# Cross-attention scores with high over low query halves in one stationary block, and each half of a query's drain signalled by itself

## The chip, the cores and the metric

The kernel runs on one core of one Trainium2 chip. The metric is the device time in microseconds (us) of one execution. Before the change it is 1949.59 us, the median of 3 runs (1947.58 to 1950.59). The engines are TensorE (PE; its weight loads are shown as PEld), VectorE (DVE), ScalarE (ACT), GpSimd (POOL) and SyncE (SP, which issues most of the DMAs).

## The reference, cut to what matters

One block of a model: a gated cross-attention and then a gated mixture of 16 experts (top 2), over 4096 tokens of width 512 (2 batches of 2048). The change touches the scores of the cross-attention alone:

```
q = layernorm(x) @ w_q.T + b_q      # 16 heads of 32
k = ctx @ w_k.T + b_k               # 128 keys a batch
scores = einsum('bhqd,bhkd->bhqk', q, k) / sqrt(32)
attn = softmax(scores); out = attn @ v; x = x + tanh(g) * (out @ w_o.T + b_o)
```

All of it is float32. The kernel multiplies in TensorE's faster float32r form and keeps the accuracy by splitting each operand into a high part (the value as float32r keeps it) and a low part (what is left). A product is then high by high, high by low and low by high: three matmuls in one accumulation (`product`, L977 to L984).

## The kernel before, in words

Phase 1 is the attention and the routing, over 8 groups of 512 tokens (4 tiles of 128). Phase 2 is the experts; the diff does not touch it. Groups 0, 1 and 7 are written out, groups 2 to 6 are a loop on each engine.

A group has eight slots, j = 0 to 7. Slot j makes the scores of token tile j % 4 for eight heads (heads 0 to 7 for j below 4, heads 8 to 15 after). The order of the rest is written out by hand in `SLOTS` (L68) and `SIDE` (L80): each slot has one product or context matmul group first, then the transposes of the probabilities of two slots earlier (`turn_probs`), then something small, then the scores, then something small again. Queries of the next group (`query`, four chunks q0 to q3 of 128 rows, four heads each, by 512 tokens) are computed in slots 7 (q0, q1) and, a group later, 0 and 1 (q2, q3). The context products (pv0 to pv3) stand in slots 6, 0, 1 and 2, the output products (O) in slots 3 to 6, the router's block product (lt) in slot 2. The side pieces are VectorE's: x, p and r are layer norms, c and t the routing (t belongs to the group two before, so there is none in groups 0 and 1).

PSUM has banks 0 to 3 for scores (two per slot), 6 and 7 for turned probabilities, and a ring of two work banks (4 and 5). Every use of a ring bank waits in `take` (L986) until the one before it in the same bank is drained. The order of uses is that of `SLOTS`; so q1 waits for q0's drain, pv1 for q2's, pv2 for q3's, lt for pv3's. VectorE and ScalarE take their work strictly in the written order.

The drain of a query chunk is two steps: ScalarE writes the high part with the bias (`query_hi`, L763, signals q_hi), then VectorE writes the low part from the same bank and the high part (`query_lo`, L1502, signals the bank drained). Only then may TensorE fill the bank again. In slot 7 ScalarE does q1 between the two halves of the slot's exponentials. On VectorE each `query_lo` stands ahead of the slot's side pieces, reciprocals and row maxima.

For the scores (`scores`, L1027), the stationary operand is the 128 rows of a query chunk by a tile of 128 tokens, and the moving one is `kbd_h` or `kbd_l`: the keys of the chunk's four heads put block-diagonally, 4 heads by 128 keys = 512 columns, zero outside of a head's own 32 rows. A slot has two chunks and so six matmuls of 512 columns. After the scores VectorE takes row maxima (`row_max`, L1513), ScalarE the exponentials (`exps`, L768, 16 instructions in eight pairs), VectorE reciprocals (L1522), POOL the normalisation (L649), TensorE the transposes, ScalarE takes them (`take_pT`, L781).

Before group 0 a prologue projects the keys, spreads them into `kbd_h` (ScalarE, L846, four copies of 32 partitions by 1024) and `kbd_l` (VectorE, L1454), and computes q0 and q1. In ScalarE's order the four copies stand just ahead of q0's high part (L850), two table loads with two tanh, q1, the high part of w_o (L858), and then slot 0 of group 0 with q2.

Of the kernel before, what the change touches and what calls it, by code (L numbers as in the profile page):

```python
# [18 lines left out]
F32R = mybir.dt.float32r  # L19
I32 = mybir.dt.int32  # L20
U32 = mybir.dt.uint32
ALU = mybir.AluOpType
# [3 lines left out]
P = 128  # L26
# [174 lines left out]
def build(nc, x, ctxT, gx, gf, wqT, bq, wkT, bk, wvT, bv, woT, bo, rwT, rb, w1, b1, w2, b2, out):  # L201
# [4 lines left out]
    with ctx:  # L206
# [16 lines left out]
        with ExitStack() as one:  # L223
# [33 lines left out]
            qT_h = sb("qT_h", [P, DC, GT], F32R)  # L257
            qT_l = sb("qT_l", [P, DC, GT], F32R)
# [229 lines left out]
        def kbd_blocks(kbd, n):  # L488

            return kbd[n * DH:(n + 1) * DH, :].rearrange("p (b c h k) -> p b c h k", b=BATCH, c=DC, h=HQ)[:, :, :, n, :]  # L490
# [242 lines left out]
        def _(act):  # L733
# [28 lines left out]

            def query_hi(w, c):  # L763
                await_filled(act, w, "q", c)
                act.activation(qT_h[:, c, :], wbank(w.bank("q", c)), ACT.Identity,
                               bias=bq_sb[:, c:c + 1]).then_inc(q_hi, 1)
# [78 lines left out]
            for n in range(HQ):  # L845
                ins = act.activation(kbd_blocks(kbd_h, n), k_rows(k_high, n), ACT.Copy)  # L846
            ins.then_inc(kbd_h_ready, 1)
            act.wait_ge(bq_scaled, 1)
            act.wait_ge(first_query_filled, 1)
            act.activation(qT_h[:, 0, :], psum[:, QUERY_BANK, :], ACT.Identity, bias=bq_sb[:, 0:1]).then_inc(q_hi, 1)  # L850
# [125 lines left out]
        def _(pe):  # L976
# [50 lines left out]
            def scores(w, g, j):  # L1027
# [7 lines left out]
                for n in range(2):  # L1035
                    c = 2 * (j // TPG) + n
                    off = (g // GPB) * (DC * HQ * KEYS) + c * HQ * KEYS
                    kh, kl = (k[:, bass.ds(off, HQ * KEYS)] for k in (kbd_h, kbd_l))
                    ins = product(psum[:, 2 * (j % 2) + n, :], [(qT_h[:, c, ts], qT_l[:, c, ts], kh, kl)])
# [383 lines left out]
        def _(dve):  # L1423
# [27 lines left out]
            def spread_k():  # L1451

                for n in range(HQ):
                    ins = dve.tensor_copy(kbd_blocks(kbd_l, n), k_rows(k_low, n))  # L1454
# [46 lines left out]

            def query_lo(w, g, c):  # L1502
                dve.wait_ge(q_hi, DC * g + c + 1)
                dve.scalar_tensor_tensor(out=qT_l[:, c, :], in0=wbank(w.bank("q", c)),
                                         scalar=bq_sb[:, c:c + 1], in1=f32(qT_h[:, c, :]),
                                         op0=ALU.add, op1=ALU.subtract).then_inc(work_drained[w.bank("q", c)], 1)
# [247 lines left out]
            dve.wait_ge(q_hi, 1)  # L1754
            dve.scalar_tensor_tensor(out=qT_l[:, 0, :], in0=psum[:, QUERY_BANK, :], scalar=bq_sb[:, 0:1],
# [208 lines left out]
```

## Time and profile before

| | |
|---|---|
| median of the runs | 1949.59 us |
| the profiled execution's own time | 1949.91 us |
| its span in the profile | 1948.1 us |
| PE busy, of the span | 1836.9 us (94%) |
| DVE busy | 1197.6 us (61%) |
| ACT busy | 1122.8 us (58%) |
| POOL busy | 489.3 us (25%) |

The busy shares are means over two phases with different limits: phase 1 ends near 475 us, phase 2 fills the rest. A matmul's duration in the trace includes its way through the array, and matmuls overlap; how fast they follow one another is read from the starts. A start in the timeline is in us from the start of the span. The loop over groups 2 to 6 repeats every 53.6 us.

### The profile page before, as it was taken

The numbers are of one execution on the slowest core, as the hardware profiler recorded it, in microseconds if no ns is written. First come the engines' busy times: TensorE is split into PE (matmuls) and PEld (weight loads), VectorE is DVE, ScalarE is ACT, GpSimd is POOL, SyncE is SP. The second block draws the span as 40 slices with busy tenths as digits, with TensorE's granted clock in tenths as the row PEclk, the third lists the DMA queues.
The fourth block names the chain that finished last, engine by engine and source line by source line (L and its number), as shares of the span: only waits on it lengthen the run. The fifth ranks groups of instructions, "written<-read, shape, count | busy, mean of one in ns | idle before, by whom it ended". The sixth has DMA issues, their size and how long they took to land.

```text
span 1948.1 us, 30913 instructions
## 1 busy us (share of the span) xinstructions
PE 1836.9 (94%) x9706; PEld 1558.4 (80%) x9707; DVE 1197.6 (61%) x3036; ACT 1122.8 (58%) x2458; POOL 489.3 (25%) x352
## 2 busy tenths in 40 slices
PE   7899999996599999999999999999999999999996
PEld 5677777774487899889888988888888888998895
DVE  7567777767375644774585468566656656448643
ACT  5777777773365544664475457565555555448543
POOL 2434445555303020311033022211303031103301
PEclk9999999997699999999999999999999999999998
DMA  6022222113335241553165144553525253426512
GB/s 232 24 85 87 86 86 76 65 60 147 103 129 147 91 141 65 167 143 110 65 204 151 65 118 163 160 140 135 145 105 148 86 160 98 118 86 189 153 57 27
DMA packets 84086, 225.06 MB, mean 116 GB/s; under 512 B 12673, under 2 KB 13313, under 8 KB 84050
## 3 DMA queue, kind: packets, MB, share of 16 engines
q1 hardware_dynamic: 63138, 181.18, 26.5%
q0 software_dynamic: 20912, 43.42, 10.6%
q8 instruction: 20, 0.33, 0.1%
q14 instruction: 16, 0.13, 0.0%
HBM read 184.04 MB, written 40.52 MB: 115 GB/s over the span
## 4 chain that ended last, share of the span: by engine, by line
PE 84%; ACT 5%; DVE 5%; issue 3%; POOL 1%; DMA 1%; DVEq 0%; SPq 0%; POOLq 0%; ACTq 0%
PE banks L981 15%; PE banks L983 14%; PE banks L982 14%; PE banks L1324 10%; PE banks L1325 10%; PE banks L1326 10%; ACT prob L774 3%; PE banks L1046 2%; PE banks L1278 2%; PE banks L1309 1%; PE banks L1310 1%; PE banks L1058 1%; DVE nmax L1516 1%; DVE y_w L1887 1%; PE banks L1074 1%
## 5 line engine op out<-in xcount | busy, mean ns | idle before, releaser
L1861 DVE TENSOR_TENSOR h_l<-h_f,h_h 128x768 fp32r<-128x768 f32 (+2 forms) x272 | 247.1, 911 | 553.2 <-ACT h_h L938 552.6
L937 ACT ACTIVATE h_f<-banks,b_cur 128x768 f32<-128x768 f32 (+2 forms) x272 | 235.6, 866 | 485.3 <-PE banks L983 484.9
L981 PE MATMUL banks<-xT_h,w_h 128*128 128x384 f32 (+4 forms) x1344 | 445.8, 332 | 10.1 <-issue 9.6
L983 PE MATMUL banks<-xT_h,w_l 128*128 128x384 f32 (+4 forms) x1344 | 444.3, 331 | 0.0
L982 PE MATMUL banks<-xT_l,w_h 128*128 128x384 f32 (+4 forms) x1344 | 443.6, 330 | 0.0
L723 POOL DMA_INDIRECT out_rows<-y_w,tab_cur x80 | 142.3, 1778 | 979.4 <-DVE y_w L1887 964.8
L1324 PE MATMUL banks<-w_h,h_h 128*128 128x512 f32 x896 | 355.0, 396 | 7.2 <-DVE h_l L1861 6.9
L1325 PE MATMUL banks<-w_l,h_h 128*128 128x512 f32 x896 | 351.2, 392 | 0.0
L1326 PE MATMUL banks<-w_h,h_l 128*128 128x512 f32 x896 | 350.0, 391 | 0.0
L981 PEld LDWEIGHTS banks<-xT_h,w_h 128*128 128x128 f32 x1344 | 255.1, 190 | 36.8 <-issue 11.3
L982 PEld LDWEIGHTS banks<-xT_l,w_h 128*128 128x128 f32 x1344 | 255.1, 190 | 17.0
L983 PEld LDWEIGHTS banks<-xT_h,w_l 128*128 128x128 f32 x1344 | 254.9, 190 | 10.4
L927 ACT ACTIVATE w_h<-raw_w 128x512 fp32r<-128x512 f32 x258 | 163.0, 632 | 131.5 <-PE banks L1326 97.2
L938 ACT ACTIVATE h_h<-banks,b_cur 128x768 fp32r<-128x768 f32 (+2 forms) x272 | 233.6, 859 | 0.0
L774 ACT ACTIVATE prob<-banks,nmax 128x128 f32<-128x128 f32 x512 | 180.4, 381 | 46.9 <-DVE nmax L1516 46.9
L1324 PEld LDWEIGHTS banks<-w_h,h_h 128*128 128x128 f32 x896 | 168.7, 188 | 39.4 <-DVE h_l L1861 8.7
L1326 PEld LDWEIGHTS banks<-w_h,h_l 128*128 128x128 f32 x896 | 168.4, 188 | 36.6
L1325 PEld LDWEIGHTS banks<-w_l,h_h 128*128 128x128 f32 x896 | 168.8, 188 | 27.7
L1846 DVE TENSOR_TENSOR w_l<-raw_w,w_h 128x512 fp32r<-128x512 f32 x258 | 176.7, 685 | 8.8 <-ACT w_h L927 8.2
L651 POOL TENSOR_TENSOR prob<-prob,rinv 128x1024 f32<-128x1024 f32 x64 | 121.4, 1898 | 236.7 <-DVE rinv L1524 236.7
L1840 DVE TENSOR_TENSOR w_l<-raw_w,w_h 128x512 fp32r<-128x512 f32 x258 | 176.4, 684 | 0.2 <-ACT w_h L915 0.2
L915 ACT ACTIVATE w_h<-raw_w 128x512 fp32r<-128x512 f32 x258 | 162.9, 631 | 7.3 <-DVEq L1834 7.3
(209 smaller groups left out, 2572.1 us busy)
## 6 DMA issues: line engine op xcount, KB each, us to landing
raw_w<-in_w SPq DMA_DIRECT2D x258, 512.0 KB, 4.1
out_rows<-x SPq DMA_DIRECT2D x33, 256.0 KB, 3.1
xr<-in_x SPq DMA_DIRECT2D x8, 1024.0 KB, 8.1
x_sb<-in_x SPq DMA_DIRECT2D x7, 1024.0 KB, 6.3
xn_rows<-xn SPq DMA_DIRECT2D x28, 256.0 KB, 2.1
b_sb<-in_b SPq DMA_DIRECT2D x16, 256.0 KB, 11.0
xg<-xn_rows,tab_next POOLq DMA_INDIRECT x85, 4.0
xn_rows<-x SPq DMA_DIRECT2D x5, 256.0 KB, 5.2
```

Source lines behind the costliest of these rows:

```text
L774: ins = act.activation(prob[:, j % 2, h, :], psum[:, 2 * (j % 2) + bank, (h % HQ) * KEYS:(h % HQ + 1) * KEYS], ACT.Exp, bias=nmax[:, j % 2 ...
L937: act.activation(h_f[:, u % 2, cols], h_filling(u)[:, cols], ACT.Gelu, bias=bias)
L938: return act.activation(h_h[:, u % 2, cols], h_filling(u)[:, cols], ACT.Gelu, bias=bias)
L981: pe.matmul(dst, ah, bh, start=(i == 0), stop=False)
L982: pe.matmul(dst, ah, bl, start=False, stop=False)
L983: ins = pe.matmul(dst, al, bh, start=False, stop=(i == n - 1))
L1324: pe.matmul(y, hh, wh, start=first, stop=False, skip_group_check=not first)
L1325: pe.matmul(y, hh, wl, start=False, stop=False, skip_group_check=not first)
L1326: ins = pe.matmul(y, hl, wh, start=False, stop=True, skip_group_check=not first)
L1840: dve.tensor_tensor(w1_l[:, n], raw1[:, r, n * D:(n + 1) * D].rearrange("p (c n) -> p c n", c=DC), f32(w1_h[:, n]), ALU.subtract).then_inc ...
L1846: dve.tensor_tensor(w2_l[:, n], raw2[:, r, n * D:(n + 1) * D], f32(w2_h[:, n]), ALU.subtract).then_inc(w2_split, 1)
L1861: return dve.tensor_tensor(h_l[:, u % 2, cols], h_f[:, u % 2, cols], f32(h_h[:, u % 2, cols]), ALU.subtract)
```

## The change

Two heads' high parts (64 rows) stand over the same heads' low parts (64 rows) in one stationary block of 128 rows. One matmul with `kbd_h`, which now has every key block twice (at its own rows and 64 rows on), gives high by high and low by high; one with `kbd_l`, whose other rows are zero, adds high by low. There are two blocks per chunk, each for half of the 512 columns: a slot goes from six matmuls of 512 columns to eight of 256. A query chunk's high part is written by two ScalarE instructions of 64 partitions, its low part by two VectorE instructions of 64 partitions, each waiting for its own half of the high part; the bank counts as drained after the second. In the prologue ScalarE spreads the high keys a second time, between q0 and the table loads.

```
-            qT_h = sb("qT_h", [P, DC, GT], F32R)
-            qT_l = sb("qT_l", [P, DC, GT], F32R)
+            qT = sb("qT_high_over_low", [P, DC, 2, GT], F32R)
...
-        def kbd_blocks(kbd, n):
-
-            return kbd[n * DH:(n + 1) * DH, :].rearrange("p (b c h k) -> p b c h k", b=BATCH, c=DC, h=HQ)[:, :, :, n, :]
+        def kbd_blocks(kbd, n, at):
+
+            return kbd[at * DH:(at + 1) * DH, :].rearrange("p (b c h k) -> p b c h k", b=BATCH, c=DC, h=HQ)[:, :, :, n, :]
+
+        def halves(a):
+
+            return slice(a * (P // 2), (a + 1) * (P // 2))
...
+            def query_high(c, src):
+                for a in range(2):
+                    own = halves(a)
+                    act.activation(qT[own, c, a, :], src[own, :], ACT.Identity, bias=bq_sb[own, c:c + 1])\
+                        .then_inc(q_hi, 1)
+
             def query_hi(w, c):
                 await_filled(act, w, "q", c)
-                act.activation(qT_h[:, c, :], wbank(w.bank("q", c)), ACT.Identity,
-                               bias=bq_sb[:, c:c + 1]).then_inc(q_hi, 1)
+                query_high(c, wbank(w.bank("q", c)))
...
             for n in range(HQ):
-                ins = act.activation(kbd_blocks(kbd_h, n), k_rows(k_high, n), ACT.Copy)
-            ins.then_inc(kbd_h_ready, 1)
+                act.activation(kbd_blocks(kbd_h, n, n), k_rows(k_high, n), ACT.Copy)
             act.wait_ge(bq_scaled, 1)
             act.wait_ge(first_query_filled, 1)
-            act.activation(qT_h[:, 0, :], psum[:, QUERY_BANK, :], ACT.Identity, bias=bq_sb[:, 0:1]).then_inc(q_hi, 1)
+            query_high(0, psum[:, QUERY_BANK, :])
+            for n in range(HQ):
+                ins = act.activation(kbd_blocks(kbd_h, n, (n + 2) % HQ), k_rows(k_high, n), ACT.Copy)
+            ins.then_inc(kbd_h_ready, 1)
...
-                    off = (g // GPB) * (DC * HQ * KEYS) + c * HQ * KEYS
-                    kh, kl = (k[:, bass.ds(off, HQ * KEYS)] for k in (kbd_h, kbd_l))
-                    ins = product(psum[:, 2 * (j % 2) + n, :], [(qT_h[:, c, ts], qT_l[:, c, ts], kh, kl)])
+                    for a in range(2):
+                        off = (g // GPB) * (DC * HQ * KEYS) + (c * HQ + 2 * a) * KEYS
+                        dst = psum[:, 2 * (j % 2) + n, 2 * a * KEYS:2 * (a + 1) * KEYS]
+                        pe.matmul(dst, qT[:, c, a, ts], kbd_h[:, bass.ds(off, 2 * KEYS)], start=True, stop=False)
+                        ins = pe.matmul(dst, qT[:, c, a, ts], kbd_l[:, bass.ds(off, 2 * KEYS)], start=False, stop=True)
                 ins.then_inc(s_filled, 1)
...
+            def query_low(g, c, src):
+                for a in range(2):
+                    own = halves(a)
+                    dve.wait_ge(q_hi, 2 * (DC * g + c) + a + 1)
+                    ins = dve.scalar_tensor_tensor(out=qT[halves(1 - a), c, a, :], in0=src[own, :],
+                                                   scalar=bq_sb[own, c:c + 1], in1=f32(qT[own, c, a, :]),
+                                                   op0=ALU.add, op1=ALU.subtract)
+                return ins
+
             def query_lo(w, g, c):
-                dve.wait_ge(q_hi, DC * g + c + 1)
-                dve.scalar_tensor_tensor(out=qT_l[:, c, :], in0=wbank(w.bank("q", c)),
-                                         scalar=bq_sb[:, c:c + 1], in1=f32(qT_h[:, c, :]),
-                                         op0=ALU.add, op1=ALU.subtract).then_inc(work_drained[w.bank("q", c)], 1)
+                query_low(g, c, wbank(w.bank("q", c))).then_inc(work_drained[w.bank("q", c)], 1)
```

## Rows read from the trace of the kernel before

**Rows 1.** Chain of waits, loop iteration 212.5 to 266.5: start us, us, what.
```profile
218.03 0.50 PE banks L981
...
245.31 1.04 PE banks L1058 x8
...
251.36 1.07 PE banks L1081 x8
...
258.60 0.04 DVE nmax L1516
...
265.00 1.22 DVE nmax L1516
```

**Rows 2.** Timeline of PE, slot 6, second and sixth score matmul: start us, us, engine, line.
```profile
222.47 0.40 PE L982 MATMUL banks<-kbd_l,qT_h 128*128 x1
...
223.41 0.39 PE L983 MATMUL banks<-kbd_h,qT_l 128*128 x1
```

**Rows 3.** Timeline of PE in phase 2, twelve matmuls of 256 columns.
```profile
700.01 0.28 PE L981 MATMUL banks<-xT_h,w_h 128*128 128x256 f32 x1
...
701.44 0.40 PE L1324 MATMUL banks<-w_h,h_h 128*128 128x512 f32 x1
```

**Rows 4.** Groups by line and form, ACT and DVE, 0 to 640 us: busy, mean ns.
```profile
L784 ACT ACTIVATE probT<-banks 128x1024 f32<-128x1024 f32 x64 | 66.5, 1039 | 3.4 <-PE banks L1046 3.4
...
L846 ACT ACTIVATE kbd_h<-oT_h 32x1024 fp32r<-32x1024 f32 x4 | 4.2, 1055 | 0.0
...
L1454 DVE CAST kbd_l<-oT_l 32x1024 fp32r<-32x1024 f32 x4 | 2.7, 685 | 0.1
```

**Rows 5.** Timeline of ACT in the loop, slots 7, 0 and 1.
```profile
228.50 0.67 ACT L765 ACTIVATE qT_h<-banks,bq_sb 128x512 fp32r<-128x512 f32 x1
229.06 1.01 ACT L784 ACTIVATE probT<-banks 128x1024 f32<-128x1024 f32 x1
...
240.21 0.36 ACT L774 ACTIVATE prob<-banks,nmax 128x128 f32<-128x128 f32 x1
...
242.95 0.74 ACT L765 ACTIVATE qT_h<-banks,bq_sb 128x512 fp32r<-128x512 f32 x1
```

**Rows 6.** Timeline of DVE in the loop, slots 7 to 1.
```profile
229.20 0.75 DVE L1504 SCALAR_TENSOR_TENSOR qT_l<-banks,bq_sb,qT_h 128x512 fp32r<-128x512 f32 x1 [2.35 <-ACT qT_h L765]
229.87 0.15 DVE L1477 TENSOR_TENSOR newton<-x_rstd 128x2 f32<-128x2 f32 x1
...
237.17 0.75 DVE L1504 SCALAR_TENSOR_TENSOR qT_l<-banks,bq_sb,qT_h 128x512 fp32r<-128x512 f32 x1 [0.26 <-issue]
...
238.69 1.23 DVE L1516 TENSOR_REDUCE nmax<-banks 128x8 f32<-128x1024 f32 x1
```

**Rows 7.** Timeline of PE in the loop: q1, pv1, pv2 with pv3.
```profile
230.29 0.40 PE L981 MATMUL banks<-xnT_h,wq_h 128*128 128x512 f32 x1
...
238.58 1.06 PE L1058 MATMUL banks<-probT,v_cur 128*32 128x512 f32 x8
...
245.24 1.92 PE L1058 MATMUL banks<-probT,v_cur 128*32 128x512 f32 x16
```

**Rows 8.** Chain of waits from 5 to 106 us, prologue and groups 0 and 1.
```profile
31.36 0.75 DVE qT_l L1504
...
33.87 2.91 ACT prob L774 x16
...
39.64 2.91 ACT prob L774 x16
```

**Rows 9.** Timeline of PE: group 0, score matmuls of slot 3, q1; group 1, pv2.
```profile
48.14 0.63 PE L981 MATMUL banks<-kbd_h,qT_h 128*128 128x512 f32 x1
...
49.00 0.63 PE L983 MATMUL banks<-kbd_h,qT_l 128*128 128x512 f32 x1
...
72.00 0.50 PE L981 MATMUL banks<-xnT_h,wq_h 128*128 128x512 f32 x1 [0.91 <-DVE qT_l L1504]
...
86.15 1.92 PE L1058 MATMUL banks<-probT,v_cur 128*32 128x512 f32 x16
```

More of the change, by code:

```diff
@@ L1453, in spread_k @@
                 for n in range(HQ):
-                    ins = dve.tensor_copy(kbd_blocks(kbd_l, n), k_rows(k_low, n))
+                    ins = dve.tensor_copy(kbd_blocks(kbd_l, n, n), k_rows(k_low, n))
                 ins.then_inc(kbd_l_ready, 1)
@@ L1753, in _ @@
             spread_k()
-            dve.wait_ge(q_hi, 1)
-            dve.scalar_tensor_tensor(out=qT_l[:, 0, :], in0=psum[:, QUERY_BANK, :], scalar=bq_sb[:, 0:1],
-                                     in1=f32(qT_h[:, 0, :]), op0=ALU.add, op1=ALU.subtract)
+            query_low(0, 0, psum[:, QUERY_BANK, :])
             query_weights_lo(2, 3)
```

## Prediction, made before the changed kernel was run

> **What bounds the kernel now.** I read the page first (PE busy 94% of the span), then the chain of waits of one loop iteration, then the timelines of PE, ACT and DVE in it, to see which engine each wait ends on. An iteration takes 53.6 us. A low part of xT on VectorE releases O3 on TensorE at 218.03, and the same comes back one period later. In between the chain stays on TensorE from O3 to pv2 and pv3 (245.31), goes over ScalarE and VectorE to lt at 251.36, runs on TensorE through the scores of slot 3, and then on VectorE from the row maxima at 258.60 to those at 265.00 [rows 1]. So TensorE is the limit for most of an iteration, and five of its eight score slots (6, 7, 0, 1, 3) stand on the chain. What the page's 94% hides is how near the others are: each query drain lands just ahead of the TensorE work that waits for its bank.
>
> **The part on TensorE.** Score matmuls of 512 columns follow one another every (223.41 - 222.47) / 4 = 0.235 us [rows 2], six are 1.41 us. The nearest row of the new shape are twelve full-height matmuls of 256 columns in phase 2, each with its own weight load: (701.44 - 700.01) / 12 = 0.119 us [rows 3], eight are 0.95 us. A slot saves 0.46 us, 64 slots 29 us if all of it counted. Bounds: nothing below 0.107 us a matmul (a quarter of the slow step of 0.43 us below), and if the new matmuls did not overlap their loads, up to the record's own 0.28 us [rows 3], 2.24 us a slot, 0.83 us more than now. I take 0.119, since these rows have the same columns, rows and loads.
> The Trainium skill speaks against the change here: "TensorE: Matmul & The Clock Gate", section "The mechanism", has it that a weight load overlaps running matmuls only where the row groups differ, and here all loads use all rows. The twelve matmuls of rows 3 also use all rows and step at less than their 0.28 us record, so this trace disagrees; by the rule the result would be the fourth rival's.
>
> **The parts on ScalarE and VectorE.** A query's high part takes ScalarE 0.57 us from its start to the next instruction (228.50 to 229.06) [rows 5], its low part takes VectorE 0.67 us (229.20 to 229.87) [rows 6]. Now there are two of each on half the partitions. What does half the partitions save? On ScalarE nothing: 1024 elements on 32 partitions took 1055 ns, on 128 partitions 1039 ns; on VectorE a copy of 32x1024, half the work of a 128x512, took 685 ns against the latter's 0.67 us [rows 4, 6], so partitions left out save nothing. Bounds of a half: 0.29 and 0.34 us (all by the work), 0.57 and 0.67 us; I take the upper ones. The extra is 0.57 us of ScalarE and 0.67 us of VectorE, 32 times each.
> The Trainium skill agrees and would give the same sum: "VectorE: DVE Perf Modes", section "Why tensor_reduce can't reduce along partition axis", has every partition as a pipeline of its own, so fewer of them are not faster.
> That each half is awaited by itself lets VectorE start after ScalarE's first half, as early as before; the drain ends one VectorE half (0.67 us) later.
>
> **One loop iteration, from O3 at 218.03.** Scores of slot 6 end 0.46 us earlier, so do pv0, the exponentials behind it, and q0's high part. Its low part starts at 229.20 - 0.46 = 228.74, its second half at 229.41, and the bank is free at 229.41 + 0.75 + 0.04 = 230.20. q1 on TensorE waits for that; it started at 230.29 [rows 6, 7]. So 0.09 us is left of the 0.92 us that slots 6 and 7 saved.
> Behind it VectorE is not idle until q2's low part: roots, reciprocals, row maxima, routing piece t 3, two norms, q1's low part, t 4. Only the 0.26 us before 237.17 is idle, shown as issue, which I keep. q2's low part therefore starts at 237.17 - 0.46 + 2 x 0.67 = 238.05, its second half at 238.72, and pv1's bank is free at 239.51. pv1 started at 238.58 [rows 6, 7]: 0.93 us later, and TensorE, ready at 238.58 - 0.09 - 0.46 = 238.03, stalls 1.5 us.
> The row maxima of slot 0 stand behind three second halves: 238.69 - 0.46 + 2.01 = 240.24, 1.55 us later [rows 6]. They are there 1.25 us after their start (record and signal), at 241.49; the exponentials of 240.21 [rows 5] are 1.28 late, and so is q3's high part, which follows them (242.95 + 1.28 = 244.23 [rows 5]). Its low part starts 0.77 us after that (record 0.74, signal 0.03), at 245.00, the second half at 245.67, free at 246.46: pv2, before at 245.24 [rows 7], is 1.22 us late. The stretch from pv2 over ScalarE (exponentials of slot 1) and pv3's drain to lt at 251.36 [rows 1] has no slack, so lt is 1.22 late. The scores of slot 3 give back 0.46; the VectorE stretch 258.60 to 265.00 and what leads to the next O3 keep the rest. **Net +0.76 us an iteration.** Slots 2, 4 and 5 save TensorE time beside that chain, worth nothing: in slots 4 and 5 exponentials, take, xT and its low part set the pace.
>
> **Prologue and group 0.** The four new copies cost ScalarE 4.25 us (1055 ns each [rows 4]). They stand ahead of the table loads, q1, w_o and q2 in its order, and the chain runs straight through these: q2's low part 31.36, exponentials 33.87 of slot 0 and 39.64 of slot 1 [rows 8]. Nothing covers the copies; ScalarE never waits there after q0. Added: 4.25 for the copies, 2 x 0.57 for the second halves of q0 and q1, 0.67 for q2's and 0.67 for q3's low half: **6.73 us**. Slot 3 of group 0 gives some back; its matmuls step (49.00 - 48.14) / 2 = 0.43 us [rows 9], TensorE's lower clock level (1.2 GHz); between 0.46 and twice that, I take 0.65.
> From group 0 to 1 TensorE already waited for q0's drain (0.91 us before 72.00 [rows 9]), so q1 is 0.67 later, and by the same steps as above, without the routing pieces, pv2 (86.15 [rows 9]) is 1.45 late; less 0.46 for slot 3: +0.99.
> From group 1 to 2 there are no t pieces on VectorE, q2 is drained in time, pv2 comes 0.17 early and slot 3 gives 0.46: -0.63. From 2 to 3 up to 6 to 7, the full case five times: +3.80. Group 7 computes no queries; slot 6 or its like gives -0.46.
>
> **The sum.** 6.73 - 0.65 + 0.99 - 0.63 + 3.80 - 0.46 = +9.8 us. The profiled execution took 1949.91 us (span 1948.1), 0.3 above the median of 1949.59; so 1959.7 for it and 1959.4, rounded to **1959.5 us**, for the median. Phase 2 (70% of the time) is not touched. A change of under 0.2% (3.9 us) can't be told from none here.
>
> **The rivals.**
> First, faster: TensorE stays the limit. If the VectorE train between q0's and q2's low parts has room that the row does not show (instructions that were waiting though drawn as busy), q2 is drained before 238.03 and q3 in time. Then five slots count, 5 x 0.46 = 2.3 us per iteration, six times 13.8; with the prologue's +6.08, -0.7 from group 0 to 1 and -0.46 it is -8.9: **1941 us**. It decides at pv1 and pv2: they wait for a query's drain or not. The same total comes out if a half costs half (0.29, 0.34: the prologue +3.6, then -1.8 six times and the ends). For: the page's DVE 61%. Against: only 0.26 us idle in those 8 us, and rows 4. Chance 0.14.
> Second, no measurable change: prologue as worked out, but about 0.7 us gained per iteration, since one of the two stalls falls away: +6.1 - 0.7 x 7 = +1, **1951 us**. Chance 0.11.
> Third, slower than I say: TensorE now waits some 5 us in the prologue for q1's drain (4.25 + 0.57, and its own second halves) and more in group 0, where it already fell to the lower clock level [rows 9]; q3, the values and the scores at twice the step, some 5 to 6 us, come in part onto the chain: +14 to +17, **1965 us**. Chance 0.08.
> Fourth, the new matmuls don't overlap their loads: +0.83 a slot instead of -0.46, two slots per iteration on the chain, 0.76 + 2 x 1.29 = 3.3 us six times: **1975 us**. Against: rows 3. Chance 0.02.
>
> **How the numbers follow.** My forecast has 0.65; its own range is 1955 to 1964 (per iteration 0.2 to 1.3). The time is that of the forecast. The 8-in-10 range reaches down over the second rival and a part of the first and up over the third: 1946 to 1967, leaving out about 0.12 below and 0.04 above. Slower by over 0.2%: forecast, third, fourth, 0.75. Within 0.2%: 0.11. Faster: 0.14.
>
> **What would show it.** Right: score matmuls in the changed trace 0.119 us apart; two ACT records of about 0.69 us and two DVE records of about 0.75 us per query chunk; first exponentials near 39.8 us, not 33.9; TensorE waiting for the low half of q2 ahead of pv1 (about 1.5 us) and of q3 ahead of pv2; a loop period of 54.4 us. Wrong: no waits at pv1 and pv2 and a period near 51.5 (first rival); the first exponentials below 38 us (the copies found cover); a step above 0.13 us (fourth); the loop right but group 0 longer by over 2 us (third).

## The result, and the profile after

The change costs 28.5 us: 1977.09 us median of 4 runs (1972.12 to 1981.06) against 1948.59 us for the kernel before beside it, a ratio of 1.0141 (95% interval 1.0127 to 1.0154). The forecast had the sign (+9.8 us, 1959.5) and a third of the size; the time lies above its range (1946 to 1967). The profiled execution took 1979.49 us, its span is 1977.7 us against 1948.1.

The page of the changed kernel:
```profile
span 1977.7 us, 31307 instructions
...
PE 1824.1 (92%) x9834; PEld 1562.6 (79%) x9835; DVE 1227.3 (62%) x3068; ACT 1151.8 (58%) x2494; POOL 490.9 (25%) x352
```
TensorE lost 12.8 us of work (1836.9 before), ScalarE gained 29.0 and VectorE 29.7. So in a span 29.6 us longer TensorE is idle 42 us longer than before.

Where the time is lost is read from one landmark that comes 64 times in phase 1, the row maxima of each slot: their start after minus that before. It is +7.08 us at the first, +8.16 in slot 3 of group 0, +28.84 in slot 3 of group 7 and +27.95 at the last. The spans differ by 29.6 us, so what comes behind the last row maxima, nearly all of it phase 2, takes 1.6 us more in this profile. From slot 3 of one group to that of the next:

```
group to group        0-1    1-2    2-3    3-4    4-5    5-6    6-7
period before, us    48.27  53.40  53.63  53.64  53.63  53.57  53.34
period after, us     51.61  55.59  57.30  57.45  55.86  57.40  54.95
difference           +3.34  +2.19  +3.67  +3.81  +2.23  +3.83  +1.61
forecast             +0.99  -0.63  +0.76  +0.76  +0.76  +0.76  +0.76
```

TensorE's timeline after: first q1 of group 0, a part of it at the lower clock, then one iteration from its O3 (235.54) to the next (292.98), then the same place one iteration later. Columns as in [rows 2]; in brackets the idle time before and what ended it.
```profile
80.80 0.50 PE L991 MATMUL banks<-xnT_h,wq_h 128*128 128x512 f32 x1 [2.11 <-DVE qT_high_over_low L1518]
...
82.65 0.63 PE L991 MATMUL banks<-xnT_h,wq_h 128*128 128x512 f32 x1
...
235.54 0.50 PE L991 MATMUL banks<-wo_h,oT_h 128*128 128x512 f32 x1 [0.79 <-DVE xnT_l L1511]
...
247.77 0.50 PE L991 MATMUL banks<-xnT_h,wq_h 128*128 128x512 f32 x1 [0.74 <-DVE qT_high_over_low L1518]
...
257.67 1.06 PE L1070 MATMUL banks<-probT,v_cur 128*32 128x512 f32 x8 [1.64 <-DVE qT_high_over_low L1518]
...
262.97 0.28 PE L1051 MATMUL banks<-kbd_l,qT_high_over_low 128*128 x1
...
263.67 0.27 PE L1051 MATMUL banks<-kbd_l,qT_high_over_low 128*128 x1
...
265.16 1.93 PE L1070 MATMUL banks<-probT,v_cur 128*32 128x512 f32 x16 [1.21 <-ACT probT L792]
...
271.42 1.06 PE L1093 MATMUL banks<-x2T,rw_sb 128*32 128x512 f32 x8 [2.04 <-DVE oT_l L1528]
...
273.38 0.63 PE L991 MATMUL banks<-wo_h,oT_h 128*128 128x512 f32 x1
273.81 0.63 PE L992 MATMUL banks<-wo_l,oT_h 128*128 128x512 f32 x1
...
292.98 0.50 PE L991 MATMUL banks<-wo_h,oT_h 128*128 128x512 f32 x1 [0.80 <-DVE xnT_l L1511]
...
328.85 1.07 PE L1093 MATMUL banks<-x2T,rw_sb 128*32 128x512 f32 x8 [2.04 <-DVE oT_l L1528]
...
330.65 0.40 PE L991 MATMUL banks<-wo_h,oT_h 128*128 128x512 f32 x1
330.89 0.39 PE L992 MATMUL banks<-wo_l,oT_h 128*128 128x512 f32 x1
```
Three things are to be seen. The score matmuls step by (263.67 - 262.97) / 6 = 0.117 us, as forecast. TensorE, which before came to q1, pv1 and pv2 without idling [rows 7], now waits 0.74, 1.64 and 1.21 us there. And behind the wait before lt at 271.42, the matmuls of O0 step by 0.43 us (273.38 to 273.81), TensorE's 1.2 GHz level; one iteration later, behind the same 2.04 us, they step by 0.24.

Windows of the changed kernel, one iteration a row; the value after POOL's is the granted clock:
```profile
177.70:235.50 57.80, 49.98 (x308) 39.55 (x308) 44.73 (x123) 44.24 (x165) 28.21 (x18) 0.97 0.20 73
235.50:293.00 57.50, 50.04 (x309) 39.52 (x309) 44.42 (x122) 44.03 (x164) 27.77 (x18) 0.97 0.22 73
293.00:348.70 55.70, 48.45 (x308) 38.36 (x308) 44.23 (x121) 43.88 (x164) 27.51 (x18) 1.00 0.22 75
348.70:406.00 57.30, 49.97 (x308) 39.52 (x308) 44.26 (x122) 43.98 (x165) 27.65 (x18) 0.97 0.22 73
```
The stretches of 57.3 to 57.8 us have a clock of 0.97, the one of 55.7 has 1.00. By the row maxima such iterations take 57.4 and 55.85 us, with the same waits in both: the 1.6 us between them go with the lower clock (experiment 8 tests it). Before, these stretches had 1.00.

ScalarE after, the prologue and then around q0's and q3's drain (against [rows 5, 8]):
```profile
24.76 1.40 ACT L769 ACTIVATE qT_high_over_low<-banks,bq_sb 64x512 fp32r<-64x512 f32 x2 [1.01 <-PE banks L993]
26.18 4.26 ACT L859 ACTIVATE kbd_h<-oT_h 32x1024 fp32r<-32x1024 f32 x4
30.46 1.28 ACT L862 ACT_TABLE_LOAD   x1
...
40.97 0.37 ACT L782 ACTIVATE prob<-banks,nmax 128x128 f32<-128x128 f32 x1 [2.86 <-DVE nmax L1534]
...
245.50 1.38 ACT L769 ACTIVATE qT_high_over_low<-banks,bq_sb 64x512 fp32r<-64x512 f32 x2
246.91 1.02 ACT L792 ACTIVATE probT<-banks 128x1024 f32<-128x1024 f32 x1
...
262.57 1.41 ACT L769 ACTIVATE qT_high_over_low<-banks,bq_sb 64x512 fp32r<-64x512 f32 x2
264.00 1.02 ACT L792 ACTIVATE probT<-banks 128x1024 f32<-128x1024 f32 x1
```
VectorE after, q0's, q1's and q2's low parts up to the row maxima of slot 0 (against [rows 6]), and q3's:
```profile
246.20 1.51 DVE L1518 SCALAR_TENSOR_TENSOR qT_high_over_low<-banks,bq_sb,qT_high_over_low 64x512 fp32r<-64x512 f32 x2 [2.34 <-ACT qT_high_over_low L769]
247.75 0.16 DVE L1489 TENSOR_TENSOR newton<-x_rstd 128x2 f32<-128x2 f32 x1
...
251.82 1.00 DVE L1497 TENSOR_SCALAR xn<-x,x_mean_var,x_rstd 128x512 f32<-128x512 f32 x2
252.86 1.51 DVE L1518 SCALAR_TENSOR_TENSOR qT_high_over_low<-banks,bq_sb,qT_high_over_low 64x512 fp32r<-64x512 f32 x2
254.41 0.17 DVE L1642 TENSOR_SCALAR den<-den 128x4 f32<-128x4 f32 x1
...
256.10 1.51 DVE L1518 SCALAR_TENSOR_TENSOR qT_high_over_low<-banks,bq_sb,qT_high_over_low 64x512 fp32r<-64x512 f32 x2 [0.28 <-issue]
257.65 0.70 DVE L1470 BATCH_NORM_STATS2 stats<-x_sb 128x6 f32<-128x512 f32 x1
...
258.47 1.23 DVE L1534 TENSOR_REDUCE nmax<-banks 128x8 f32<-128x1024 f32 x1
...
263.30 1.51 DVE L1518 SCALAR_TENSOR_TENSOR qT_high_over_low<-banks,bq_sb,qT_high_over_low 64x512 fp32r<-64x512 f32 x2 [1.22 <-ACT qT_high_over_low L769]
```
From a pair's start to the next instruction ScalarE takes 246.91 - 245.50 = 1.41 us and VectorE 247.75 - 246.20 = 1.55. One undivided instruction took 0.57 and 0.67 to its successor. So a query costs 0.84 and 0.88 us more, not 0.57 and 0.67: the second half, and what follows the pair, start only when the record before has ended. A whole instruction is followed 0.11 and 0.08 us before its record ends [rows 5, 6].

### The profile page after: what moved, and what is told of

Read it like the earlier page. It is cut to its first block, busy times and chain, and to the rows that moved or that the text cites. A ratio compares the mean times of both kernels' runs of the same rounds, so it can differ in the third digit from the quotient of the medians.

```text
span 1977.7 us, 31307 instructions
## 1 busy us (share of the span) xinstructions
PE 1824.1 (92%) x9834; PEld 1562.6 (79%) x9835; DVE 1227.3 (62%) x3068; ACT 1151.8 (58%) x2494; POOL 490.9 (25%) x352
## 4 chain that ended last, share of the span: by engine, by line
PE 76%; ACT 9%; DVE 8%; issue 4%; POOL 1%; DMA 1%; DVEq 0%; ACTq 0%; SPq 0%; POOLq 0%
PE banks L991 13%; PE banks L993 12%; PE banks L992 12%; PE banks L1336 10%; PE banks L1337 10%; PE banks L1338 10%; ACT prob L782 5%; PE banks L1290 2%; DVE nmax L1534 1%; PE banks L1322 1%; PE banks L1321 1%; DVE qT_high_over_low L1518 1%; ACT qT_high_over_low L769 1%; PE banks L1058 1%; PE banks L1070 1%
```

## Experiments

Each ratio is to the kernel before, measured beside that run. Periods below are those of the row maxima of slot 3, groups 2 to 6, in the profiled execution; "clean" is an iteration at clock 1.00.

**1. The divided drains alone.**
```
-  act.activation(qT_h[:, c, :], src, ACT.Identity, bias=bq_sb[:, c:c + 1])
+  for a in range(2):      # and the same for VectorE's low part
+      own = halves(a)
+      act.activation(qT_h[own, c, :], src[own, :], ACT.Identity, bias=bq_sb[own, c:c + 1])
```


> The kernel before, with each query drain (high part on ScalarE, low part on VectorE) written as two instructions of 64 partitions, each with its own signal and wait; the score matmuls, their operands and the prologue's copies stay as they were. Theory (the split drains are the cost): a pair of halves takes 1.41 us on ScalarE and 1.51 on VectorE where one full instruction took about 0.57 and 0.67 of its engine, so ScalarE loses about 0.85 and VectorE about 0.87 us per query; the first exponentials come about 3 us later, each iteration grows by 2.3 to 2.8 us, and the time is 1968 to 1975 us. Rival (the new shape of the score matmuls or the four added copies are what costs): this kernel stays within 2 us of the kernel before.


Measured: 1971.02 us, ratio 1.0104 (1.0087 to 1.0121). First row maxima +2.08, last +20.96, period 56.5, all of it at clock 1.00. Three quarters of the loss are here; the rival that blames the scores' shape or the copies is out for the loop. A period of 56.5 is also above the 55.85 of the changed kernel's clean iteration: the new scores give 0.65 back.

**2. The new scores alone.**
```
   act.activation(qT[:, c, 0, :], src, ...)              # 128 partitions
   dve.scalar_tensor_tensor(out=qT[:, c, 1, :], ...)     # 128 partitions
```


> The change's score matmuls alone: 8 matmuls of 256 columns per slot from one stationary block, with the query drains in one full instruction of 128 partitions per engine (block 0 gets the high part, block 1 the low part) and without the four second copies of the keys. It leaves out the right pairing of high and low parts, so the scores and the routing differ, and the work after phase 1 may too; phase 1's times are to be read (the first row maximum of each group of queries, and phase 2's start). Theory (the score matmuls gain, the drains lose): phase 1 ends 10 to 16 us before that of the kernel before, 1.5 to 2.3 us per iteration, and about 40 us before that of the changed kernel. Rival (the shape costs too, for instance by loads that are not overlapped): phase 1 is no shorter than before.


Measured: phase 1 ends 13.41 us earlier than before and 41.4 us earlier than in the changed kernel, period 51.95: 1.68 us gained per iteration. (This kernel leaves out the right pairing of high and low parts, so its routing differs and the whole, 1957.79 us, isn't comparable.) Where the drains are left whole, the new score matmuls gain time, though not the 2.3 us of the first rival.

**3. One engine's drain divided.** ScalarE's alone, then VectorE's alone.
```
   for a in range(2):
       own = slice(a * (P // 2), (a + 1) * (P // 2))
       ins = act.activation(qT_h[own, c, :], ...)        # high_halved
       ins = dve.scalar_tensor_tensor(out=qT_l[own, c, :], ...)   # low_halved
```


> The kernel before with only ScalarE's high part of the loop's query drains in two instructions of 64 partitions, one signal behind the second; VectorE's low part stays one instruction. Both halves split cost 2.9 us per iteration (56.5 against 53.6). Theory (VectorE sets the pace, ScalarE's loss only delays what VectorE waits for): about 0.7 us later per drain where VectorE waits for it, 0.5 to 1.5 us per iteration, 1953 to 1960 us. Rival (ScalarE's loss is the greater part, by pv2 behind its transposes): 2 us per iteration and over, 1964 us or more.

> The kernel before with only VectorE's low part of the loop's query drains in two instructions of 64 partitions; ScalarE's high part stays one instruction. Theory (VectorE sets the pace): 1.5 to 2.5 us per iteration, 1960 to 1967 us, so that the two parts add up to the 2.9 us of both. Rival (it is the sum of the two that matters, each alone has cover): under 0.7 us per iteration here, and under 0.7 with ScalarE's halves alone.


Measured: 1960.79 us, ratio 1.0059 (1.0042 to 1.0076), period 54.66, +1.03 for ScalarE; 1967.24 us, 1.0092 (1.0075 to 1.0109), period 56.22, +2.59 for VectorE. VectorE's is the larger part. Both times lie slightly over what I allowed, by 0.8 and 0.2 us. The two together cost 2.9, less than their sum of 3.6. ScalarE's run signals only behind its second half, so VectorE starts later in it than in the kernel with both divided; that can be a part of this. Neither has the cover that the rival claimed.

**4. VectorE's low part whole, beside the new scores and ScalarE's halves.**
```
-  for a in range(2): ... scalar_tensor_tensor(out=qT[halves(1 - a), c, a, :], ...)
+  dve.scalar_tensor_tensor(out=qT[:, c, 1, :], in0=src, ...)
```


> The changed kernel, its new score matmuls and its four added copies included, with ScalarE's high part still in two halves of 64 partitions but VectorE's low part in one instruction of 128 partitions. It leaves out the right pairing of high and low parts, so the routing and the work after phase 1 differ; phase 1's times are to be read. Theory (VectorE's second instruction per query is what turns TensorE's saving into waiting): the loop's period is 52.5 to 53.5 us (51.95 with undivided drains, plus the 1.0 that ScalarE's halves alone cost), at least 2.4 us below the 55.85 of the changed kernel's undisturbed iteration, and no stretch at the lower clock comes back in every iteration. Rival (ScalarE's halves cost more beside the new matmuls than beside the old ones): 54.5 us or more.


Measured: clean period 53.89, two others 55.33 and 55.42 at clock 0.97. (It too leaves out the right pairing, so the 1980.25 us of the whole aren't comparable.) Neither side's number: ScalarE's halves cost 1.94 us here, nearly twice the 1.03 beside the old scores, and the low clock did come back in some iterations. My theory that VectorE's second instruction alone eats the gain is wrong. With 1, 2 and 3 this gives a table of clean periods:

```
                         old scores   new scores   gain of the new scores
drains whole               53.63        51.95        1.68
ScalarE's divided          54.66        53.89        0.77
both divided               56.5         55.85        0.65
```
With less work on TensorE, less of a drain is covered. ScalarE's division alone takes over half of the gain. TensorE's waits in one iteration of this kernel:
```profile
PE banks L1093 <- DVE oT_l L1524: 2.2, 1, 2.2
...
PE banks L1070 <- ACT probT L792: 0.9, 1, 0.9
...
PE banks L991 <- DVE qT_high_over_low L1516: 0.7, 1, 0.7
PE banks L1070 <- DVE qT_high_over_low L1516: 0.3, 1, 0.3
```
pv1's wait is down to 0.3 us from 1.64, but q1's 0.7 is there, and pv2's 0.9 is for ScalarE's transposes, not for a low part.

**5. Is it the second instruction or the partitions? Two instructions of 256 columns.**
```
+  cols = slice(a * (GT // 2), (a + 1) * (GT // 2))
+  act.activation(qT_h[:, c, cols], wbank(...)[:, cols], ...)    # and VectorE's low part alike
```


> The kernel before with each query drain of the loop written as two instructions of 128 partitions and 256 columns (instead of two of 64 partitions and 512 columns); scores and copies as before. Theory (instructions on part of the partitions do not overlap the next one, those on all partitions do): the ScalarE pair takes about 0.8 us and the VectorE pair about 0.9, so that each query costs some 0.2 us more per engine than one instruction, a quarter of what the 64-partition halves cost; the time is 1951 to 1957 us. Rival (any second instruction costs this, whatever its partitions): pairs of 1.1 to 1.3 us, and a time of 1960 to 1970 us.


Measured: 1949.96 us, ratio 1.0000 (0.9991 to 1.0010). Its ScalarE and VectorE timelines:
```profile
244.19 0.88 ACT L767 ACTIVATE qT_h<-banks,bq_sb 128x256 fp32r<-128x256 f32 x2
244.90 1.08 ACT L786 ACTIVATE probT<-banks 128x1024 f32<-128x1024 f32 x1
```
```profile
245.10 0.88 DVE L1508 SCALAR_TENSOR_TENSOR qT_l<-banks,bq_sb,qT_h 128x256 fp32r<-128x256 f32 x2 [1.40 <-ACT qT_h L767]
245.89 0.37 DVE L1466 BATCH_NORM_AGGREGATE x_mean_var<-stats 128x2 f32<-128x6 f32 x4
```
A pair costs 0.71 us of ScalarE and 0.79 of VectorE to the next start, 0.14 and 0.12 more than one instruction, and the next instruction starts before the pair's record ends (244.90 against 245.07, 245.89 against 245.98). Divided by columns the drains are free in the total, a little under what I allowed; divided by partitions they cost 20 us. It isn't the number of instructions. Two things differ: each record is shorter (480 and 487 ns on average, where a half of 64 partitions takes as long as a whole instruction), and the overlap with the next instruction is kept.

The lost overlap, however, doesn't come from having only 64 partitions. VectorE with its low part alone divided (experiment 3), at the place of the lines from 251.82 above:
```profile
243.65 1.00 DVE L1485 TENSOR_SCALAR xn<-x,x_mean_var,x_rstd 128x512 f32<-128x512 f32 x2
244.57 1.51 DVE L1506 SCALAR_TENSOR_TENSOR qT_l<-banks,bq_sb,qT_h 64x512 fp32r<-64x512 f32 x2
246.11 0.17 DVE L1627 TENSOR_SCALAR den<-den 128x4 f32<-128x4 f32 x1
```
Here the first half, 64 partitions from partition 0 on, starts 0.08 us before the record ahead of it ends (244.57 against 244.65), like a whole instruction. In the changed kernel the first half reads from partition 0 but writes from partition 64 on, and it starts 0.04 us after that end (252.86 against 252.82). The second half, which starts at another partition than the first, and the instruction behind the pair, which goes back to partition 0, don't overlap in either. On ScalarE the first half overlaps in the changed kernel too (245.50, where the record ahead ends at 245.59): there it reads and writes from partition 0 on. So what these traces show is that the overlap is lost where the partition at which an instruction starts changes. No run has two instructions of 64 partitions with the same start in a row.

**6. ScalarE's pair made one instruction.**
```
-  for a in range(2): act.activation(qT[own, c, a, :], src[own, :], ...)
+  act.activation(qT[:, c, :, :], src.unsqueeze(1).broadcast_to([P, 2, GT]), ...)
```


> The changed kernel with the high part of a query written by one ScalarE instruction of 128 partitions and 2 x 512 elements into both blocks, after which VectorE's two low halves overwrite the places that are theirs; nothing is left out. Theory (ScalarE's pair of halves costs 1.41 us because its two instructions do not overlap): the one instruction takes about 1.0 us and the next follows it without a gap, so that pv2, which waits for ScalarE behind q3's drain, comes 0.4 us earlier per iteration, and the time is 2 to 4 us below the changed kernel, 1973 to 1975 us. Rival (VectorE alone sets the pace, and its first low half now waits for all 1.0 us instead of 0.7): the same time within 1 us, or up to 2.5 us slower.


Measured: 1980.05 us, ratio 1.0155 (1.0129 to 1.0181); in the profile the period is 58.05 with the low clock in nearly every iteration, 0.65 over the changed kernel's 57.4. The instruction took 1136 ns, not 1.0 us, and VectorE, which now starts behind the whole of it and not behind a half of 0.70, is later: the rival, with 3.0 us even a little more than it allowed. So in this order of work the two signals are worth more than what ScalarE saves of its own time.

**7. VectorE's side pieces moved ahead of the drains that they delayed.**
```
-    (["r stats 3"], ["r mean", "r half"], ["t 1"]),
-    (["r root", "t 2"], ["t 3", "r norm 2", "r norm 3"], ["t 4"]),
+    (["r stats 3"], ["r mean", "r half"], ["t 1", "t 2", "t 3"]),
+    (["r root"], ["t 4", "r norm 2", "r norm 3"], []),
```


> The changed kernel with three pieces of VectorE's side work moved ahead: the routing pieces t 2 and t 3 from slot 7 to the end of slot 6, and t 4 from the end of slot 7 to just behind its row maximum; nothing is left out. Theory (VectorE's train of q0, q1 and q2 halves with the side pieces between them decides when q2's low half, and with it the first attention product pv1, comes): q2's low half ends about 1.2 us earlier per iteration, phase 1 is 6 to 7 us shorter, more if TensorE then stays at 2.4 GHz; the time is 1966 to 1972 us. Rival (another wait, for ScalarE or for the row maximum that these pieces now delay, takes its place): within 1.5 us of the changed kernel's 1977, or slower.


Measured: 1965.35 us, ratio 1.0080 (1.0058 to 1.0101), 11.7 us below the changed kernel. The period is 54.2 to 54.3 (one of 55.9): 1.5 us less for VectorE's train, and in all but that one the 1.6 of the low clock gone with it. pv1's wait falls from 1.64 to 0.4; pv2's stays at 1.2 behind ScalarE and lt's at 2.0. So the 2 us before lt don't bring the lower clock by themselves.

**8. TensorE kept busy ahead of lt.**
```
+  for _ in range(3 if j in (2,) else 1):     # slot 2's scores, three times over
       for n in range(2): ...
```


> The changed kernel with the scores of slot 2 computed three times over into the same places, so that TensorE has 16 more matmuls of 256 columns (1.9 us) per iteration ahead of the place where it otherwise stands idle for 2 us for VectorE's drain of the attention output; the result is the same. Theory (in most iterations the matmuls behind that idle time run at the lower granted clock and cost 1.6 us more): the added 1.9 us lies in time that was idle, TensorE stays at 2.4 GHz, and the time falls by up to 8 us, to 1969 to 1975. Rival (the lower clock there costs nothing, since VectorE sets the pace): the time stays within 1 us of the changed kernel's, or grows by up to 13 us if the added work is on the path.


Measured: 1968.89 us, ratio 1.0091 (1.0074 to 1.0108): with 1.9 us of useless matmuls per iteration the kernel is 8.2 us faster. Its timeline around lt and its windows:
```profile
268.12 1.06 PE L1094 MATMUL banks<-x2T,rw_sb 128*32 128x512 f32 x8 [0.16 <-DVE oT_l L1529]
269.45 0.40 PE L992 MATMUL banks<-wo_l,oT_h 128*128 128x512 f32 x1
```
```profile
177.70:235.50 57.80, 52.24 (x336) 41.82 (x335) 46.29 (x127) 45.77 (x177) 27.86 (x17) 1.00 0.21 73
235.50:293.00 57.50, 51.95 (x342) 41.89 (x340) 45.79 (x124) 45.51 (x172) 27.85 (x18) 1.00 0.23 82
348.70:406.00 57.30, 51.79 (x338) 40.72 (x336) 45.29 (x122) 44.59 (x166) 29.16 (x18) 1.00 0.23 81
```
The idle time before lt is 0.16 instead of 2.04 us, O0's records are 0.40 us, every window has clock 1.00, and all periods from group 2 to group 6 are 55.7 to 55.8. At the last row maxima that is 6.5 us less, which is what the lower clock cost from group 1 on; the waits at q1, pv1 and pv2 are the same as without the added work (0.73, 1.65 and 1.21 us). The other 1.7 us of the 8.2 come later and aren't explained.

**9. The prologue's copies on GpSimd; then with 7.**
```
+  pool.wait_ge(keys_high, DC)
+  for n in range(HQ): ins = pool.tensor_copy(kbd_blocks(kbd_h, n, (n + 2) % HQ), k_rows(k_high, n))
```


> The changed kernel with the four second copies of the high keys done by GpSimd instead of ScalarE; nothing is left out. Theory (the copies delay ScalarE's start by their own time, which nothing hides): the first exponentials come 4.2 us earlier and the whole is 4.2 us below the changed kernel, about 1973 us. Rival (the first scores then wait for GpSimd's copies, or VectorE's low half bounds the start anyway): below 1 us gained, or a loss of up to 4 us.

> The changed kernel with both remedies: the second copies on GpSimd (alone 4.0 us better) and VectorE's side pieces t 2, t 3, t 4 ahead (alone 11.7 us better); nothing is left out. Theory (separate places, so they add): 1977.1 - 4.0 - 11.7 = 1961.4, within 1960 to 1963 us, still 12 us above the kernel before, which is then the price of the divided drains alone. Rival (they share a part): 1964 us or more.


Measured: 1973.08 us, ratio 1.0116 (1.0099 to 1.0133), 4.0 us below the changed kernel; with the side pieces moved too 1963.38 us, 1.0071 (1.0044 to 1.0098), 13.7 below, where 15.7 was the sum and 1963 my upper end. Between adding up and sharing 2 us this can't tell, since single times of one kernel lie 4 us apart. The first exponentials gained 3.2 us in this profile, since q0's high part started 1.06 us later in it (25.82 against 24.76); with that it is the 4.26 us of the copies' records. Of the 1.06, 0.87 was there before any key was copied: ScalarE's first drain, behind the key product, started at 14.85 instead of 13.98. Mended in both places the change is still 13 us slower than the kernel before.

**10. Scores on half the contraction rows, drains whole.** The zero blocks of the keys are what the change tried to use. They can be left out instead: two heads' 64 rows against their own keys, the other two's 64 rows at the same time in the other half of the array, each half into its own bank.
```
-  product(psum[:, 2 * (j % 2) + n, :], [(qT_h[:, c, ts], qT_l[:, c, ts], kh, kl)])
+  for q, k in ((qT_h, kbd_h), (qT_h, kbd_l), (qT_l, kbd_h)):
+      for a in range(2):
+          own = slice(a * (P // 2), (a + 1) * (P // 2))
+          pe.matmul(psum[:, 2 * (j % 2) + a, 2 * n * KEYS:2 * (n + 1) * KEYS], q[own, c, ts],
+                    k[own, off + 2 * a * KEYS:off + 2 * (a + 1) * KEYS],
+                    start=(q is qT_h and k is kbd_h), stop=(q is qT_l))
```


> The kernel before with its query drains as they were and no second copies, and with each product of the scores as two matmuls of 64 contraction rows and 256 columns, the upper and the lower half of the array, into two banks; these leave out the zero blocks of the keys, and the heads of a chunk land in other banks, so the exponentials and the row maxima go by position. TensorE's loop over the groups is written out, since these operands need fixed addresses. Nothing is left out of the result. Theory A (the two halves of the array work at the same time): a pair takes 0.12 us, a slot's scores 0.71 us instead of 1.41, and with the drains unharmed phase 1 falls by some 1.7 us per iteration and more, as with the changed score matmuls alone: 1933 to 1940 us. Theory B (they run one after the other): 12 matmuls of 0.119 us, 1.43 us as before, and 1949 to 1952 us. Either way a longer list of instructions on TensorE may add some us of its own.


Measured: **1937.26 us**, ratio 0.9936 (0.9918 to 0.9954), 12.4 us faster than before and 40 faster than the change; periods 51.64 to 51.81, phase 1 ends 10.0 us earlier. The drains are whole here as in experiment 2, and the period is nearly the same (51.95 there) though each slot has another 0.24 us less of score matmuls: beyond that point TensorE's saving hardly counts. That phase 1 nevertheless ends 3.4 us later than there goes mostly with groups 1 to 2 and 6 to 7 (52.87 and 52.79 us at clock 0.97, against 51.31 and 51.46 at 1.00). TensorE's timeline; x2 is a pair, one matmul in each half of the array:
```profile
239.74 0.28 PE L1042 MATMUL banks<-kbd_l,qT_h 64*128 64x256 f32 x2
239.86 0.28 PE L1042 MATMUL banks<-kbd_h,qT_l 64*128 64x256 f32 x2
239.98 0.28 PE L1042 MATMUL banks<-kbd_h,qT_h 64*128 64x256 f32 x2
240.09 0.28 PE L1042 MATMUL banks<-kbd_l,qT_h 64*128 64x256 f32 x2
```
The next pair starts 0.12 us later: two matmuls in the time of one. Six pairs take 0.71 us where the change's eight matmuls take 0.95 and the old six 1.41.

**11. Controls and one step further.** The kernel before with TensorE's loop written out, as 10 needs it; and 10 with the side pieces of 7 moved.


> The kernel before with TensorE's loop over the groups written out and nothing else changed: the control for the kernels with 64-row matmuls. Theory (their gain is in the scores alone): within 1 us of the kernel before. Rival (the loop's registers or branches cost time): 2 us or more below it, which would have to be taken off their gain.

> The kernel with the scores as pairs of 64-row matmuls and undivided drains, and VectorE's side pieces t 2, t 3 and t 4 moved ahead as in the run that moved them; nothing is left out. Theory (VectorE's train before pv1 and exponentials 0 decides here too, since TensorE has 1.7 us less to do): another 0.5 to 1 us per iteration, 1931 to 1935 us. Rival (here VectorE's train was in time): within 1 us of 1937, or slower by what the row maxima now wait.


Measured: 1950.36 us, ratio 1.0003 (0.9992 to 1.0013): the gain of 10 isn't the written-out loop. And 1937.93 us, 0.9933 (0.9915 to 0.9950): phase 1 ends 1.2 us earlier than in 10, which the total doesn't show. It is the rival: in 10, too, TensorE doesn't wait for a query's drain at pv1 or pv2. The control had one iteration of 55.28 us with the slow O0 among those of 53.7: the old program, too, stands close enough to the lower clock to fall into it now and then.

## Why the prediction was right in its direction and wrong in its size

The mechanism held: TensorE's saving is spent waiting for divided drains. So did the step of 0.119 us for the new matmuls (0.117), and with it that the fourth rival (loads not overlapped) was not the cause though its 1975 us is the nearest number. Also right were: 64 partitions not cheaper than 128 (684 ns and 749 ns a half); the wait at pv1 (1.5 forecast, 1.64 measured); q1 at the same place after O3 (12.26 us before, 12.23 after, -0.09 forecast). That the wait at pv1 came so close is in part luck: the bank was free 0.65 us later than forecast, and TensorE was ready 0.5 us later as well. Of the signs that I named, the first exponentials came at 40.97 us and not 39.8, and the period is 57.4 and not 54.4. What failed, counted from O3 (218.03 before, 235.54 after), in one iteration:

```
                       before    after   difference   forecast
q1                     12.26     12.23     -0.03        -0.09
pv1                    20.55     22.13     +1.58        +0.93
row maxima, slot 0     20.66     22.93     +2.27        +1.55
pv2                    27.21     29.62     +2.41        +1.22
lt                     33.33     35.88     +2.55        +1.22
next O3                53.6      57.44     +3.8         +0.76
```
**The term for a half was mis-sized.** "I take the upper ones", 0.57 and 0.67 us, were starts-to-next-start of a whole instruction. In a divided pair that distance is the whole record, 0.70 and 0.77, so that a query costs 0.84 and 0.88 us more. Three queries stand ahead of the row maxima of slot 0, three times 0.21 us for VectorE: that is the 0.7 missing there and at pv1. My own rows held it: four copies on 32 partitions of 1055 ns, each at another start partition, filled 4.2 us of busy time, which is no overlap at all [rows 4], while whole ones of 0.67 were followed after 0.57 [rows 5]. I read from rows 4 only the duration. That a second instruction by itself doesn't lose the overlap, and that a change of the start partition goes with the loss, is shown under experiment 5.

**pv2's releaser was wrong.** I had it wait for q3's low half. It waits for the transposes of slot 7 that ScalarE takes behind q3's high part (262.57, 1.41, then 264.00, then pv2 at 265.16): ScalarE's own second half, 0.84 us, stands on this path, where I had charged ScalarE nothing. But q3's drain wasn't far ahead: VectorE's pair from 263.30 ends at 264.81, so the bank alone would have let pv2 start some 0.3 us earlier. Of the 1.19 us missing at pv2 the wrong releaser is thus 0.3, and 0.8 come from the exponentials of slot 0, late by the first term. The line of the code was there (the wait on the taken transposes ahead of pv0 and pv2); I followed only the bank's drain. Experiments 3 (ScalarE alone 1.03) and 4 (1.94) show what ScalarE's halves cost in all.

**The lower clock was placed in group 0 only, and only in a rival.** It occurred from group 1 on: +1.6 us in four iterations of the profile, 6.5 us in all by experiment 8. Another 1.6 us of it are in group 0 (below). The seven stretches from group to group cost 16.5 us beyond the forecast (20.7 against 4.2), and the lower clock is about half of that; the rest goes with the two terms above, without a run that separates them. What separates an iteration that falls to 1.2 GHz from one that doesn't, with the same 2.04 us of idle time before lt in both, stays open. The single times of the changed kernel are also further apart (1972.12 to 1981.06, against 1947.14 to 1950.59 before); that a varying number of slow stretches makes this is likely, since each is 1.6 us, but wasn't looked at run by run.

**The prologue** was +8.07 us at slot 1 against 6.73: the copies exactly (4.26 against 4.25), the halves short by the same lost overlap. Slot 3 of group 0 gave nothing back (+8.16), where I had taken off 0.65. Group 0 to 1 is +3.34 against +0.99. TensorE waits 2.11 us at 80.80 for q0's low part (0.91 before [rows 9]); against slot 3 that makes q1 0.64 us later, as forecast (0.67). But then a part of q1 steps at the lower clock (0.63 us records from 82.65): the 24 matmuls from q1 on take 7.22 us instead of 5.58, 1.64 us that the forecast hasn't. Group 1 to 2 was to gain 0.63; experiment 8 has +0.55 there without the lower clock. TensorE's waits in it are 0.74 us at q1, 0.42 at pv1 and 1.19 at pv2, the last for the transposes that ScalarE takes: the path that I had not charged.

**The rivals.** The first, faster, was wrong on VectorE's train: moving its pieces (experiment 7) gains 1.5 us per iteration, so the train does set the pace. TensorE staying the limit was nearer in experiment 2, with 13.4 us of gain at the end of phase 1.

## What to carry to other kernels

Before dividing an instruction of ScalarE or VectorE by partitions, charge each part the full record, to its end: a half of 64 partitions took as long as all 128, and where the start partition changed, the overlap with the next instruction was lost too. A saving on the engine that sets the pace is worth only what the others leave of it: 1.68 us with whole drains was 0.65 with divided ones, and the wait that ends last may be for an engine that the edit only lengthened. Where half of a block-diagonal operand is zero, two matmuls of half the contraction rows side by side saved more of TensorE's time here than stacking parts in one stationary block (0.71 against 0.95 us a slot), and asked nothing of the drains. And when a profile shows a longer stretch of idle TensorE, compare the step of the matmuls behind it before and after: the price may be there, and filling the gap with useless work tells how much.

## What the runs showed of the hardware

Two fp32r matmuls of 64 rows and 256 columns, in the upper and the lower half of the array and into two banks, ran at the same time: a pair every 0.12 us (experiment 10), the step of one full-height matmul of 256 columns. On ScalarE and VectorE two instructions of 64 partitions and 512 columns took 1.41 and 1.55 us to the next start, two of 128 partitions and 256 columns 0.71 and 0.79 for the same elements (experiment 5). An instruction of 64 partitions overlapped the one ahead of it by 0.08 us on VectorE when it started at the same partition, and by nothing when it read or wrote from another one (experiments 3 and 5). GpSimd made the four key copies of 32x1024 in 4.63 us, ScalarE in 4.26. And 1.9 us of added matmuls per iteration made the kernel 8 us faster, by keeping TensorE at 2.4 GHz (experiment 8).
